# Raw expert weights of seven experts read one place above their own, five pieces split after the last scan

## Chip, cores and metric

One NeuronCore of a Trainium2 chip runs the whole program. The metric is device time in microseconds of one execution, the median over several executions. Lower is better.

## What is computed

Two residual blocks on `x` of shape (4, 512, 512). The first is a state-space scan whose drive is a context tensor and whose gate is the layer-normed `x`. The second is a mixture of experts on the layer-normed result, with a shared expert (1408 hidden) and eight routed experts (352 hidden), two of them chosen for each token:

```python
x = x + tanh(g_xattn[0]) * ssm(ctx_1024, layernorm(x))
h = layernorm(x)
shared = (silu(h @ sh_gate_w.T) * (h @ sh_up_w.T)) @ sh_down_w.T
combine = top2(softmax(h @ router_weight.T))        # weights of 2 of 8 experts, each token
out = sigmoid(h @ shared_gate_w.T) * shared
for e in range(8):
    gate, up = split(h @ gate_up_proj[e].T)
    out = out + (silu(gate) * up @ down_proj[e].T) * combine[:, e:e+1]
x = x + tanh(g_ffn[0]) * out
```

## The kernel before, in words

Every engine has its own program, written out by hand, and they meet only at semaphores. What stands in one engine's program is done in that order, so a wait holds everything behind it. The work goes by batch row (four of them, `B = 4`).

While row `bb` is scanned (`scanning`), TensorE does the gate and up products of the shared expert for row `bb - 1`. After the scan comes a part (`between`) in which the scanned row is normalised and routed while TensorE does the 11 down products of row `bb - 1` (`CH = 11` chunks of the shared expert). After the last scan, `between(3)` has nothing ahead to prepare: it holds the down products of row 2, the mean, the variance and the router of row 3, and four `turn`s that transpose row 3 to token rows.

Then comes the closing part (`closing`, L756): the shared expert of row 3 by itself. For each chunk c TensorE does 24 up matmuls (L670) and 12 down matmuls (L692), in the order up(0), up(1), down(0), up(2), down(1), up(3) and so on, to up(10), down(9), down(10). The split weights of a chunk come back from DRAM: `load_up(c)` (L387, 512 KB) into one of two slots, and `load_down` (L392, 256 KB). Beside it GpSimd scatters a list of tokens by expert into DRAM, 32 indirect DMAs of four bytes for each of 128 partitions (L1659), reads the list back (L1662), and, when VectorE has made `listed` of it (L1577, L1580), gathers the token rows of the first tiles (L1669).

Last comes the expert loop: 39 tiles of 128 tokens, each with the weights of one expert out of the big buffer `land` (seen as `wall`, one place of XW/2 = 4352 four-byte columns for each expert). TensorE enters it when all pieces are split (`experts_lo` at 24), VectorE's `finish(3)` is done (`fin_ok`) and the first gathered rows have landed (`turn_x`).

The expert weights reach `wall` in 24 pieces (`PIECES`), three for each expert: two of 704 KB (`x_up`) and one of 768 KB (`x_down`). SyncE loads a raw piece (`load_piece`, L399). ScalarE writes its high half (`split_piece`, L1014, an ACTIVATE at L1021) and VectorE its low half (`low_piece`, L1436, at L1439). For an expert below `EARLY` the raw piece is put into `land`, one place above the expert's own, and the splits of that expert wait until all three of its pieces have landed (`arrived`, L297). A raw piece of any other expert goes to one of the two halves of `w32`, by turns, so that its load waits until the piece two before it is split (`next_piece`, L403). The table `beside_chunk` says how many pieces are split beside each chunk of the closing part, on ScalarE behind `both(c)` (tanh and high half of the hidden row), on VectorE behind `chunk(c)`.

SyncE's queue decides the order of all this. In `between(3)` it loads pieces 0 to 2 between the loads of down chunks 6 and 7 (L498) and pieces 3 to 5 at its end (L508). In the closing part it does, for each chunk: `load_up(c + 2)` after u_ready, one piece, `load_down(c + 2)` after `down(c)`, further pieces. Beside chunk 0 it puts pieces 6 to 10 in a row after `down(0)`, with `load_up(3)` behind them.

Of the kernel before, what the change touches and what calls it, by code (L numbers as in the profile page):

```python
# [38 lines left out]
B, L, DI = 4, 512, 512  # L39
# [3 lines left out]
E, I_MOE, I_SH = 8, 352, 1408  # L43
# [21 lines left out]
HC = HS / (2 * WS * WS)  # L65
EARLY = 3
AT_ONCE = 6
# [43 lines left out]
def program(nc, x_nat, x_t, ctx_t, g_xattn, g_ffn, win_t, conv_w, conv_b, xproj_t, dt_t, dt_b, a_log, d_skip,  # L111
# [9 lines left out]
    with ExitStack() as ctx:  # L121
# [196 lines left out]

        beside_chunk = [2, 3, 3, 3, 2, 2, 2, 2, 2, 2, 1]
        split_by = [sum(beside_chunk[:c + 1]) for c in range(CH)]  # L320
        assert split_by[-1] == PIECES


# [25 lines left out]
        def _(sp):  # L349
# [49 lines left out]
            def load_piece(j):  # L399
                e, src, cols, at, step, raw = piece(j)  # L400
                sp.dma_start(raw, src).then_inc(early_in[e] if e < EARLY else raw_in[j % 2], 16)

            def next_piece(j):  # L403
                sp.wait_ge(s["experts_lo"], j - 1)
                load_piece(j)

# [76 lines left out]
            def between(bb):  # L483
                b = bb - 1
                ahead = bb + 1 < B
                if ahead:
                    load_xn(bb + 1)
                else:
                    sp.wait_ge(s["prod_ready"], SL * B)
                for c in range(4, 7):  # L490
                    next_down(b, c)
                if ahead:
                    store_bc(bb + 1)
                    load_bc(bb + 1, 0)
                    load_bc(bb + 1, 1)
                else:
                    for j in range(AT_ONCE // 2):
                        load_piece(j)  # L498
                for c in range(7, CH - 1):
                    next_down(b, c)  # L500
                sp.wait_ge(s["down_done"], CH * b + 8)
                load_up(1)
                next_down(b, CH - 1)

            for bb in range(1, B):
                scanning(bb)
                between(bb)
            for j in range(AT_ONCE // 2, AT_ONCE):  # L508
                load_piece(j)

            b = B - 1
            sp.wait_ge(s["down_done"], CH * b)
            load_down(b, 0)
            load_down(b, 1)
            store_base(b - 1)
            store_x16(b)
            for c in range(CH):
                g = CH * b + c
                if c + 2 < CH:
                    sp.wait_ge(s["u_ready"], g + 1)  # L520
                    load_up(c + 2)

                pieces = range(split_by[c - 1] + 2 if c else 0, split_by[c] + 2)
                pieces = [j for j in pieces if 3 * EARLY + 2 <= j < PIECES]
                for j in pieces[:1]:
                    next_piece(j)
                if c + 2 < CH:
                    sp.wait_ge(s["down_done"], g + 1)
                    load_down(b, c + 2)
                for j in pieces[1:]:  # L530
                    next_piece(j)
                if c == 0:
                    sp.wait_ge(s["base_out"], 16 * ET * b)
                    for j in range(AT_ONCE, 3 * EARLY + 2):
                        load_piece(j)

# [27 lines left out]
        def _(pe):  # L564
# [191 lines left out]
            def closing():  # L756
# [11 lines left out]
                for c in range(CH):  # L768
                    if c + 1 < CH and c >= 1:
                        up_of(c + 1)  # L770
                    down(b, c)
                    if c == CH - 4:
                        pe.wait_ge(s["rows_ok"], 1)
                        pe.transpose(ps[1][:, 0:NT], rows_f[:], ident[0:NT, 0:NT]).then_inc(s["list_ps"], 1)
# [96 lines left out]
        def _(act):  # L871
# [142 lines left out]
            def split_piece(j):  # L1014
                e, src, cols, at, step, raw = piece(j)
                arrived(act, j)
                if 0 < e <= EARLY:
                    act.wait_ge(s["experts_lo"], 3 * e)
                if e == E - 1:
                    act.wait_ge(s["base_out"], 16 * ET * (B - 1))  # L1020
                act.activation(wall[:, e, at:at + cols], raw, ACT.Copy, scale=WS).then_inc(s["experts_hi"], 1)  # L1021
# [46 lines left out]
            def between(bb):  # L1068
# [14 lines left out]
                else:  # L1083
                    squares(bb)
                    token_rstd(bb)
                    x_high(bb, range(ET))

            def scanning(bb):
# [30 lines left out]

            for t in range(ET):  # L1120
                rows_out(B - 1, t)
            router_exps(B - 1)
            both(0)
            both(1)

            act.wait_ge(s["lg_ok"], B)
            act.wait_ge(s["xl_ok"], ET * B)
            for c in range(CH):
# [37 lines left out]
        def _(ve):  # L1166
# [341 lines left out]
            def between(bb):  # L1508
# [7 lines left out]
                if ahead:  # L1516
                    convolution(bb + 1, (2, 3))
                    silu_u(bb + 1)
                normed(bb)
                if ahead:  # L1520
# [36 lines left out]
            route_top(B - 1)  # L1557
            route_choice(B - 1)
            finish(B - 2)
            route_weights(B - 1)  # L1560
# [11 lines left out]
            for c in range(CH):  # L1572
                if c >= 2:
                    chunk(c)
                if c == NP - 1:
                    ve.wait_ge(s["listed_in"], 16)
                    ve.tensor_copy(rows_f[:], rows_i[:]).then_inc(s["rows_ok"], 1)  # L1577
                if c == NP:
                    ve.wait_ge(s["list_ps"], 1)
# [157 lines left out]
```

## Time and profile before

| what | value |
|---|---|
| median of 3 runs | 1238.72 us |
| the three runs | 1240.21, 1238.72, 1225.39 us |
| the profiled execution | 1226.36 us |
| its span, first to last instruction | 1224.3 us |
| TensorE busy, share of the span | 1004.7 us, 82% |
| VectorE, ScalarE, GpSimd busy | 856.6, 528.0, 540.9 us |
| expert loop and what follows, from the first expert matmul | 923.5 us to the end |

The profiled execution took 1226.36 us, 2.06 us more than its span. The busy times overlap: no share of an engine says by itself what a change is worth. What counts is which wait ends last in the stretch that the change touches, here from 745 us (end of the last scan) to 923.5 us.

### The profile page before, as it was taken

The page shows a single profiled execution, that of the slowest core. Times are in us where ns is not written, and L with a number is a line of the kernel's source. Part 1 is how long each engine was busy: PE and PEld are TensorE (multiplying, and loading weights), DVE is VectorE, ACT ScalarE, POOL GpSimd, SP SyncE. Part 2 cuts the span into 40 slices and gives each one's busy share as a digit, 9 for nine tenths or more (in the row PEclk, how much of TensorE's full clock was granted, in tenths as well). Part 3 has the DMA queues.
Part 4 walks back from the last instruction along what each step waited for, and adds up shares of the span by engine and source line. Part 5 has one row for each costly group of instructions (what it writes and reads, how often), then busy time and mean ns, then how long its engine had stood idle before and what let it go on. Part 6 is the DMA issues. An engine that isn't in the chain of part 4 may idle for free.

```text
span 1224.3 us, 13899 instructions
## 1 busy us (share of the span) xinstructions
PE 1004.7 (82%) x4476; PEld 488.8 (40%) x4477; DVE 856.6 (70%) x1117; ACT 528.0 (43%) x801; POOL 540.9 (44%) x281
## 2 busy tenths in 40 slices
PE   5456567799999999999998998957788999999920
PEld 1112122444443444444443443523335666666610
DVE  4899997889998789998789995272553333333334
ACT  3664435654435564444655443242433333343300
POOL 0276651378871367890358891166001111111055
PEclk7697888599999999999999999988899999999965
DMA  4355531353312452331343323486664222222267
GB/s 173 140 181 205 175 134 52 98 172 120 111 61 64 155 186 89 122 101 61 123 172 121 120 86 124 173 186 87 241 209 143 86 86 86 86 81 82 60 192 263
DMA packets 54253, 159.28 MB, mean 130 GB/s; under 512 B 8419, under 2 KB 8944, under 8 KB 53184
## 3 DMA queue, kind: packets, MB, share of 16 engines
q1 hardware_dynamic: 47472, 140.06, 34.9%
q0 software_dynamic: 6736, 18.66, 5.4%
q8 instruction: 24, 0.39, 0.1%
q14 instruction: 21, 0.17, 0.0%
HBM read 127.98 MB, written 30.71 MB: 130 GB/s over the span
## 4 chain that ended last, share of the span: by engine, by line
PE 57%; DVE 21%; issue 8%; DMA 5%; ACT 4%; POOL 2%; SPq 0%; DVEq 0%; POOLq 0%; ACTq 0%
PE ps_gu L670 12%; PE acc L794 12%; PE acc L611 9%; PE acc L692 7%; DVE land L1273 7%; PE ps_gu L819 6%; DVE land L1262 5%; POOL land L1676 2%; DMA w<-x_up 2%; DMA wup<-up_split 2%; DVE land L1187 2%; PE ps_gu L580 2%; DVE land L1283 2%; PE ps L782 1%; PE ps L632 1%
## 5 line engine op out<-in xcount | busy, mean ns | idle before, releaser
L1627 POOL TENSOR_TENSOR land<-land 128x1024 f32<-128x1024 f32 x124 | 377.0, 3046 | 210.9 <-DVE land L1247 101.8
L670 PE MATMUL ps_gu<-xh,wup 128*128 128x512 f16 x704 | 222.0, 384 | 48.5 <-DVE mbuf L1360 25.8
L1273 DVE TENSOR_TENSOR_SCAN land<-ps,land 128x512 f32<-128x512 f32 x192 | 226.9, 1209 | 0.4
L959 ACT ACTIVATE ps<-land,amat 128x512 f32<-128x512 f32 x192 | 132.5, 691 | 207.1 <-DVE land L1273 207.1
L611 PE MATMUL acc<-w,ident 128*128 128x512 f32 x384 | 183.8, 601 | 12.8 <-DVE w L1283 12.7
L794 PE MATMUL acc<-land,wup 128*128 x936 | 153.4, 314 | 0.0
L1669 POOL DMA_INDIRECT xst<-x_dram,listed x39 | 37.3, 956 | 243.3 <-PE ps L782 210.2
L670 PE MATMUL ps_gu<-xl,wup 128*128 128x512 f16 x352 | 135.4, 385 | 0.0
L670 PEld LDWEIGHTS ps_gu<-xh,wup 128*128 128x128 f16 x704 | 69.6, 99 | 159.0 <-issue 69.3
L611 PE MATMUL acc<-land,ident 128*128 128x512 f32 x128 | 77.5, 742 | 63.5 <-DVE land L1283 63.5
L1283 DVE TENSOR_TENSOR w<-land 128x1024 f32<-128x1024 f32 x96 | 117.5, 1224 | 3.9 <-PE acc L611 1.3
L611 PEld LDWEIGHTS acc<-w,ident 128*128 128x128 f32 x384 | 72.8, 192 | 84.0 <-issue 53.0
L794 PEld LDWEIGHTS acc<-land,wup 128*128 128x128 f16 x936 | 88.9, 98 | 41.1
L1462 DVE COPY wup<-ps 128x768 f16<-128x768 f16 x39 | 21.8, 558 | 106.0 <-PE ps L808 106.0
L819 PE MATMUL ps_gu<-land,wup 128*128 x351 | 82.1, 379 | 0.8 <-DVE wup L1462 0.8
L1639 POOL TENSOR_TENSOR xl<-land,xh 128x512 f16<-128x512 f32 x16 | 18.7, 1195 | 121.3 <-ACT xh L979 121.3
L611 PEld LDWEIGHTS acc<-land,ident 128*128 128x128 f32 x128 | 26.0, 224 | 114.9 <-DVE land L1283 94.5
L692 PE MATMUL acc<-wdown,land 128*128 128x512 f16 x252 | 61.6, 400 | 1.3 <-DVE land L1301 1.0
L1036 ACT ACTIVATE hhi<-mbuf 128x352 f16<-128x352 f32 x39 | 19.4, 497 | 88.8 <-DVE mbuf L1452 88.8
L1659 POOL DMA_INDIRECT list_dram<-token,pos x32 | 37.9, 1185 | 43.0 <-DVE past L1428 33.6
L670 PEld LDWEIGHTS ps_gu<-xl,wup 128*128 128x128 f16 x352 | 34.7, 99 | 48.6 <-issue 17.4
L1676 POOL DMA_INDIRECT land<-y_dram,pos x32 | 32.5, 1017 | 38.7 <-DMA y_dram<-wdown 29.3
(179 smaller groups left out, 1467.6 us busy)
## 6 DMA issues: line engine op xcount, KB each, us to landing
land<-bc_dram SPq DMA_DIRECT2D x32, 1024.0 KB, 5.6
wup<-up_split SPq DMA_DIRECT2D x44, 512.0 KB, 3.4
y_dram<-wdown SPq DMA_DIRECT2D x39, 256.0 KB, 2.0
w<-w_raw SPq DMA_DIRECT2D x11, 768.0 KB, 5.2
wdown<-down_split SPq DMA_DIRECT2D x32, 256.0 KB, 2.7
w<-x_up SPq DMA_DIRECT2D x10, 704.0 KB, 5.5
up_split<-wup SPq DMA_DIRECT2D x11, 512.0 KB, 2.6
land<-x_up SPq DMA_DIRECT2D x6, 704.0 KB, 6.2
```

The costliest lines, as they stand in the source:

```text
L611: last = pe.matmul(acc[:, e, :], ident[:], slots[:, e % 2, n, :], start=False, stop=(n == 1 and u >= SL - ET), skip_group_check=True)
L670: last = pe.matmul(bank[:], wup[:, slot, at:at + P], rhs[:, k, :], start=(n == 0), stop=(n == UPS // 2 - 1), skip_group_check=True)
L692: last = pe.matmul(acc[:, m, :], lhs[:, P * m:P * (m + 1)], down_tile(slot, low), start=(c == 0 and n == 0), stop=(c == CH - 1 and n == 2) ...
L794: last = pe.matmul(bank, xgt[:, slot, (ET * xlow + k) * P:(ET * xlow + k + 1) * P], wall[:, bass.ds(e, 1), at:at + I_MOE].rearrange("p a b ...
L819: last = pe.matmul(ps_y[slot][:], ht[:, slot, (KH * hlow + k) * P:(KH * hlow + k + 1) * P], wall[:, bass.ds(e, 1), at:at + DI].rearrange(" ...
L959: act.activation(ps[n], delta[:, e, :], ACT.Exp, scale=amat[:, e, 2 * t + n:2 * t + n + 1])\
L1262: ve.tensor_tensor_scan(st[:, e % 2, :, :].rearrange("p n l -> p (n l)"), da_bank0[e % 2].rearrange("p n l -> p (n l)"), dbu[:, e % 2, :, ...
L1273: ve.tensor_tensor_scan(st[:, e % 2, n, :], ps[n], dbu[:, e % 2, n, :], 0.0, ALU.mult, ALU.add).then_inc(s["scan_n"], 1)
L1283: ve.tensor_tensor(slots[:, e % 2, :, :], st[:, e % 2, :, :], bc[:, t % 2, 2:4, :], ALU.mult)\
L1627: pool.tensor_tensor(dbu[:, e % 2, :, :], du[:, e:e + 1, :].broadcast_to([P, 2, L]), bc[:, t % 2, 0:2, :], ALU.mult).then_inc(s["dbu_ready ...
L1659: pool.indirect_dma_start(list_dram, rows(ap=pos[:, k, t:t + 1], axis=0), token[:, t:t + 1], None)\
L1676: pool.indirect_dma_start(y_of[k][:, t, :], None, y_dram, rows(ap=pos[:, k, t:t + 1], axis=0))\
```

## The change

`EARLY` goes from 3 to 7: the raw pieces of experts 0 to 6 are all read into `land`, one place above their own, and only those of expert 7 use `w32`. Five pieces are split in `between(3)`. SyncE loads two pieces right after the last scan, four after the load of down chunk 6, three more after the last of row 2, and the rest by a table `loads_after`, without a wait for a split except for the last. The list of tokens is made two steps later (chunks 8, 9 and 10 in place of 7, 7 and 8).

```diff
-EARLY = 3
+EARLY = E - 1
...
-        beside_chunk = [2, 3, 3, 3, 2, 2, 2, 2, 2, 2, 1]
-        split_by = [sum(beside_chunk[:c + 1]) for c in range(CH)]
+        ahead_pieces = 5
+        beside_chunk = [1, 2, 2, 2, 2, 2, 2, 2, 2, 1, 1]
+        split_by = [ahead_pieces + sum(beside_chunk[:c + 1]) for c in range(CH)]
         assert split_by[-1] == PIECES
+        loads_after = {0: (9, 10, 11), 1: (12, 13), 2: (14, 15), 3: (16, 17), 4: (18, 19), 5: (20, 21), 6: (22,), 8: (23,)}
...
-            def next_piece(j):
-                sp.wait_ge(s["experts_lo"], j - 1)
-                load_piece(j)
...
                 else:
                     sp.wait_ge(s["prod_ready"], SL * B)
+                    for j in range(2):
+                        load_piece(j)
                 for c in range(4, 7):
                     next_down(b, c)
...
-                    for j in range(AT_ONCE // 2):
+                    for j in range(2, AT_ONCE):
                         load_piece(j)
...
-            for j in range(AT_ONCE // 2, AT_ONCE):
-                load_piece(j)
-
             b = B - 1
             sp.wait_ge(s["down_done"], CH * b)
             load_down(b, 0)
             load_down(b, 1)
+            for j in range(AT_ONCE, 3 * 3):
+                load_piece(j)
             store_base(b - 1)
             store_x16(b)
             for c in range(CH):
...
                 if c + 2 < CH:
                     sp.wait_ge(s["u_ready"], g + 1)
                     load_up(c + 2)
-
-                pieces = range(split_by[c - 1] + 2 if c else 0, split_by[c] + 2)
-                pieces = [j for j in pieces if 3 * EARLY + 2 <= j < PIECES]
-                for j in pieces[:1]:
-                    next_piece(j)
-                if c + 2 < CH:
                     sp.wait_ge(s["down_done"], g + 1)
                     load_down(b, c + 2)
-                for j in pieces[1:]:
-                    next_piece(j)
-                if c == 0:
-                    sp.wait_ge(s["base_out"], 16 * ET * b)
-                    for j in range(AT_ONCE, 3 * EARLY + 2):
-                        load_piece(j)
+                for j in loads_after.get(c, ()):
+                    if j == 3 * 6:
+                        sp.wait_ge(s["base_out"], 16 * ET * b)
+                    if j == PIECES - 1:
+                        sp.wait_ge(s["experts_lo"], j - 1)
+                    load_piece(j)
...
-                    if c == CH - 4:
+                    if c == CH - 2:
                         pe.wait_ge(s["rows_ok"], 1)
...
-                if e == E - 1:
-                    act.wait_ge(s["base_out"], 16 * ET * (B - 1))
...
                     squares(bb)
+                    split_piece(0)
+                    split_piece(1)
                     token_rstd(bb)
                     x_high(bb, range(ET))
+                    split_piece(2)
+                    split_piece(3)
...
-            for t in range(ET):
-                rows_out(B - 1, t)
+            rows_out(B - 1, 0)
             router_exps(B - 1)
+            rows_out(B - 1, 1)
+            split_piece(4)
+            rows_out(B - 1, 2)
+            rows_out(B - 1, 3)
             both(0)
             both(1)
-
-            act.wait_ge(s["lg_ok"], B)
-            act.wait_ge(s["xl_ok"], ET * B)
...
+                else:
+                    low_piece(0)
+                    low_piece(1)
                 normed(bb)
...
             route_choice(B - 1)
+            low_piece(2)
+            low_piece(3)
+            low_piece(4)
             finish(B - 2)
...
-                if c == NP - 1:
+                if c == NP:
                     ve.wait_ge(s["listed_in"], 16)
...
-                if c == NP:
+                if c == CH - 1:
                     ve.wait_ge(s["list_ps"], 1)
```

ScalarE after the last scan, before. L966 squares the centred row, L971 and L973 (token_rstd) make the reciprocal root of the variance, L979 the high half of the normed row, L991 and L995 the token rows.

```order
L966 ACTIVATE land<-land 128x512 x4
L971 ACT_TABLE_LOAD
L971 ACTIVATE mbuf<-ps,eps 128x512
L973 ACT_TABLE_LOAD
L973 ACTIVATE mbuf<-mbuf 128x512
L979 ACTIVATE xh<-land 128x512 x4
L991 ACTIVATE x1tok<-ps_gu 128x512
L995 ACTIVATE xst<-ps_gu 128x1024
```

The same place in the change, where each line number is five or more lower and L1014 is the split of a piece.

```order
L961 ACTIVATE land<-land 128x512 x4
L1014 ACTIVATE land<-land 128x1408 x2
L966 ACT_TABLE_LOAD
L966 ACTIVATE mbuf<-ps,eps 128x512
L968 ACT_TABLE_LOAD
L968 ACTIVATE mbuf<-mbuf 128x512
L974 ACTIVATE xh<-land 128x512 x4
L1014 ACTIVATE land<-land 128x1536
L1014 ACTIVATE land<-land 128x1408
L986 ACTIVATE x1tok<-ps_gu 128x512
L990 ACTIVATE xst<-ps_gu 128x1024
```

Two splits now stand ahead of the table load and of the root of the variance, and two behind the high half.

SyncE's queue at the start of the closing part, before: from the stores of row 2 on (L415), with L387 the up loads, L392 the down loads, L401 the pieces.

```order
L415 DMA base_dram<-w 128x512 x2
L409 DMA x_dram<-xst 128x4x1024
L387 DMA wup<-up_split 128x2048
L392 DMA wdown<-down_split 128x1024
L401 DMA land<-x_up 128x1408 x2
L401 DMA land<-x_down 128x1536
L401 DMA w<-x_up 128x1408 x2
L387 DMA wup<-up_split 128x2048
L392 DMA wdown<-down_split 128x1024
L387 DMA wup<-up_split 128x2048
```

The same place in the change (L391 the up loads, L396 the down loads, L405 the pieces).

```order
L415 DMA base_dram<-w 128x512 x2
L409 DMA x_dram<-xst 128x4x1024
L391 DMA wup<-up_split 128x2048
L396 DMA wdown<-down_split 128x1024
L405 DMA land<-x_up 128x1408 x2
L405 DMA land<-x_down 128x1536
L391 DMA wup<-up_split 128x2048
L396 DMA wdown<-down_split 128x1024
L405 DMA land<-x_up 128x1408 x2
L391 DMA wup<-up_split 128x2048
L396 DMA wdown<-down_split 128x1024
L405 DMA land<-x_down 128x1536
```

Three pieces in place of five stand ahead of the up load of chunk 3, and two stand ahead of each of the next ones, where there were none ahead of that of chunk 4.

## Rows read from the trace of the kernel before

**Rows 1.** Stretches: length, busy PE, PEld, DVE, ACT, POOL; PEclk, DMA share, GB/s.

```profile
745.50:791.00 45.50, 44.26 (x229) 23.81 (x230) 11.61 (x30) 14.97 (x22) 5.21 (x4) 0.96 0.43 155
784.00:800.00 16.00, 14.80 (x87) 7.74 (x86) 7.92 (x28) 5.04 (x9) 0.00 (x0) 1.00 0.95 352
...
804.25:831.00 26.75, 7.93 (x36) 3.46 (x37) 16.19 (x13) 12.31 (x11) 21.31 (x18) 0.73 0.91 188
831.00:842.00 11.00, 11.00 (x38) 4.43 (x39) 2.07 (x3) 2.48 (x3) 8.52 (x9) 0.73 0.09 23
842.00:863.50 21.50, 15.61 (x72) 6.73 (x70) 8.12 (x7) 5.36 (x6) 7.62 (x7) 1.00 0.92 139
867.30:918.50 51.20, 45.68 (x195) 19.58 (x196) 29.83 (x30) 21.33 (x22) 2.35 (x2) 0.93 0.64 228
923.50:1170.00 246.50, 245.75 (x1816) 155.69 (x1815) 79.26 (x156) 94.96 (x154) 34.01 (x36) 1.00 0.27 84
```

**Rows 2.** Chain of waits that ended last, 807 to 923 us: start us, us, what.

```profile
807.60 23.36 DMA wup<-up_split
...
831.00 8.30 PE ps_gu L670 x24
...
841.89 5.18 PE ps_gu L670 x24
847.07 2.60 PE acc L692 x12
...
867.34 7.20 PE ps_gu L670 x24
...
914.35 4.18 PE acc L692 x12
```

**Rows 3.** Waits of PE from 791 to 924 us: us in total, times, longest.

```profile
PE ps_gu L670 <- DMA wup<-up_split: 21.4, 2, 18.8
PE ps_gu L670 <- DVE mbuf L1360: 8.5, 4, 7.1
PE acc L692 <- DVE hlo L1372: 4.0, 1, 4.0
```

**Rows 4.** SyncE's queue, the issues named in the text: start us, us.

```profile
757.30 0.90 SPq L401 DMA_DIRECT2D land<-x_up  x2
...
804.25 0.32 SPq L392 DMA_DIRECT2D wdown<-down_split  x1
...
807.60 1.07 SPq L387 DMA_DIRECT2D wup<-up_split  x1
```

**Rows 5.** Timeline of ScalarE around the root of the variance.

```profile
754.92 1.28 ACT L971 ACT_TABLE_LOAD   x1
760.37 0.69 ACT L971 ACTIVATE mbuf<-ps,eps 128x512 f32<-128x512 f32 x1 [4.17 <-PE ps L625]
```

**Rows 6.** Timeline of VectorE, the normed row.

```profile
763.03 3.46 DVE L1317 TENSOR_TENSOR land<-land,mbuf 128x512 f32<-128x512 f32 x4 [8.79 <-ACT mbuf L973]
```

**Rows 7.** Timeline of PE from 767.9 us, the router of row 3.

```profile
767.94 3.63 PE L632 MATMUL ps<-land 128*128 128x9 f32 x32
```

**Rows 8.** DMA issues from 757.2 to 757.6 us: KB, us to landing.

```profile
land<-x_up SPq DMA_DIRECT2D x1, 704.0 KB, 4.3
```

**Rows 9.** Source line L1021, splits on ScalarE from 800 us: ns min/median/max.

```profile
L1021 ACT ACTIVATE land<-land x9: 1359/1376/1467, 805.4 to 840.7; 128x1408 f16<-128x1408 f32 x6, 128x1536 f16<-128x1536 f32 x3
```

**Rows 10.** Timeline of GpSimd: first scatter, read of the list, first two gathers.

```profile
803.31 1.15 POOL L1659 DMA_INDIRECT list_dram<-token,pos  x1 [33.58 <-DVE past L1428]
...
863.03 0.58 POOL L1662 DMA_DIRECT2D rows_i<-list_dram  x1 [12.36 <-DMA list_dram<-token,pos]
896.46 1.02 POOL L1669 DMA_INDIRECT xst<-x_dram,listed  x1 [32.85 <-DVE listed L1580]
897.77 1.33 POOL L1669 DMA_INDIRECT xst<-x_dram,listed  x1 [0.30 <-issue]
```

**Rows 11.** DMA issues from 916 to 920 us, the gather among them.

```profile
xst<-x_dram,listed POOLq DMA_INDIRECT x1, 7.3
```

## The prediction

> **What bounds the kernel now.** I looked first at the stretches from the end of the last scan on [rows 1]. The reader is to see three things there. From 745.5 to 791 us PE is busy for 44.26 of 45.50 us: this part is bound by PE, and what holds PE there is paid in full. From 923.5 us on, in the expert loop, PE is busy for 245.75 of 246.50 us, with the same instructions in both kernels: nothing changes there. Between them lies the closing part, and there PE is busy for only 7.93 of 26.75 us in one stretch, 15.61 of 21.50 in another and 45.68 of 51.20 in the last. One chunk is 24 up matmuls of 5.18 us together and 12 down matmuls of 2.60 us [rows 2], 7.78 us; the closing part runs from 791 to 918.53 us and holds 11 of them, 85.6 us of work in 127.5 us. So about 42 us are to be had here at the very most.
>
> Then the chain of waits [rows 2] and the waits of PE [rows 3]. Two waits for an up load make 21.4 us, 18.8 of them before up(3): its load was issued at 807.60 and took 23.36 us. Waits for `mbuf` make 8.5 us, one of 7.1: ScalarE and VectorE stood at a raw piece that had not landed, and tanh and gate of the next chunk stood behind it. 4.0 us are the last chunk's low half, held in the same way. The rest is PE's clock: after the 18.8 us wait 24 up matmuls took 8.30 us for 5.18, and 7.20 after the wait of 7.1 [rows 2]; the granted clock is 0.73 in that stretch [rows 1].
>
> Why did the load take 23.36 us? Not for its own bytes. From 784 to 800 us, with the queue full, the DMA engines move 352 GB/s. From 804.25 to 831 us, also full (share 0.91), they move 188, and from 842 to 863.5 us (share 0.92) 139 [rows 1]. In just this time GpSimd's scatters of the list are in flight, the first at 803.31 us, the last landed before 863.03 [rows 10]. I read this as the scatters slowing the loads.
>
> **The change, part by part.** *Splits between the last scan and the closing part.* Two splits now stand on ScalarE ahead of the root of the variance, and the first waits for all three pieces of expert 0. Piece 2 is issued behind down chunk 6, where piece 0 was issued before, at 757.30 us [rows 4]. That one took 4.3 us to land for 704 KB [rows 8]; 768 KB take 4.7, so it lands at 762.0. Two splits of 1.38 us [rows 9] end at 764.8. The table load, which ran before in the idle time at 754.92 us, now stands behind the splits: 1.28 us, 766.1. The root then takes what it took, 760.37 to 763.03 us, so 2.66 us, and the normed row 3.46 us [rows 5, 6]: 768.7, then 772.2 us. PE's router needs it and started at 767.94 us [rows 7]. PE waits 4.2 us, and I add 0.8 us for a lower clock after it (12 down matmuls took 4.18 us for 2.60 after the last wait of 4.0 us [rows 2, 3]; the bounds are 0 and 1.6). Sum: +5.0 us, on the path. The splits of pieces 2 to 4 lie behind the high half and beside the 11 down products; they cost nothing, as ScalarE is busy for 14.97 of 45.50 us there [rows 1]. If that cover were gone, each would cost 1.4 us.
>
> *Loads in the closing part.* Down(0) ended at 804.25 us, when SyncE's next load went out [rows 4]; now at 809.3. Before, 256 KB of down weights, pieces 6 to 10 (four of 704 KB and one of 768, 3584 KB) and 512 KB of up(3) were issued from there on and had landed at 830.96 us: 4352 KB in 26.7 us, 163 KB/us. Now three pieces stand ahead: 256 + 2176 + 512 = 2944 KB, 18.1 us, and up(3) starts at 827.4 us instead of 831.0. But the other pieces have only moved behind it. Ahead of up(4) come 256 + 1408 + 512 = 2176 KB, ahead of up(5) 256 + 1472 + 512 = 2240 KB, ahead of up(6) again 2240. Each needs 13.3 to 13.7 us at that rate, and PE only 7.78 us a chunk. The queue does not run dry: down(2) ends at about 837, before up(4) has landed at 840.7. So until the scatters have landed, the closing part is bound by the loads: 9600 KB in 58.9 us, and up(6) starts at 868.2 us. Before it was 867.34 [rows 2]. The waits for `mbuf` become waits for up loads, and nothing is won up to here.
>
> *After the scatters.* Here the gain lies. Five up and six down products are left, 25.9 + 15.6 = 41.5 us, and 2.0 us for the clock after a wait, as at 867.34: 43.5 us, against 51.2 before. The raw pieces no longer wait for a split to free `w32`, and a load of 2240 KB at 352 GB/s takes 6.5 us, under the 7.78 of PE. Down(10) ends at 911.7 us instead of 918.53, 6.8 us earlier.
>
> *The list, made later.* `listed` is now made beside the last chunk, so the gathers start when the last low half is done, 2.7 us before the end of down(10): 909.0 us, with 0.7 us for copy and wake-up (an estimate), the second 1.31 us later [rows 10], at 911.0. A gather took 7.3 us to land beside the base loads [rows 11], and an up load of 704 KB without any scatter 4.3; I take 5.5. Then about 1 us of transposes, an estimate: 917.5 us. The other way, down(10) and `finish`, took 923.5 - 918.5 = 5.0 us: 916.7. So 0.8 us of the gain are lost, with bounds of 0 and 2.6.
>
> Sum against the profiled execution: +0.9 us up to up(6) (the 5.0 of the splits among it), -7.7 after it, +0.8 at the end: -6.0. 1226.36 us becomes 1220.4. The runs shown stand at two levels, 1225.4 and about 1239, and the profiled one is at the lower; the median is at the upper. Against it the same -6.0 gives 1232.7, which I predict.
>
> Bounds of the rate: 188 GB/s (184 KB/us, the first stretch whole) gives up(6) at 861.5, up(7) at 873.3 and down(10) at 907.0 us, in all -10.7. The other end is rival C.
>
> **The rivals.** *B, the loads run at full rate.* The Trainium skill (DMA: Bandwidth & Descriptors, "Queues, rings and completion order") says that each DMA engine takes turns between the queues that have work, at packet borders; by it a few small scatters would cost the loads next to nothing. As a mechanism of this kernel: the slow stretches came from what was queued, not from the scatters, and are gone. At 344 KB/us the 2944 KB land 8.6 + 2.3 us after 809.3, at 820.2 us, and from there PE is bound by itself: 8 x 5.18 + 9 x 2.60 + 2 = 66.8 us, down(10) at 887.0, -31.5, with the end -30.7: 1195.7 us by the profiled execution. Against it: two full queues at 188 and 139 GB/s [rows 1], both beside scatters. The same page ("Specifications") says that transfers under 512 B are done as read-modify-write; the scatters are of four bytes, and with that rule the trace agrees.
>
> *C, slower: scatters and loads hold each other up.* In the second stretch, 842 to 863.5 us, the rate was 139 GB/s, 136 KB/us [rows 1]. Before, the DMA engines were nearly idle from 831 to 842 us (share 0.09 [rows 1]), so the scatters could catch up; now the queue is never dry, and they may go on until 880 us. Then 9600 KB take 70.6 us, up(6) starts at 879.9, down(10) ends at 923.4, 4.9 us later than before, with the end 5.7: 1232.1 us by the profiled execution, 1244.4 by the median. It decides from a rate under 148 KB/us, where up(6) starts after 874.2 us. For it: the read of the list waited 12.36 us for its last scatter [rows 10]. Against it: the rate from 804.25 us on, when the queue was full too.
>
> *D, the change does not do what it says:* some of the splits wait for pieces of an expert that are issued late (piece 12 needs 14), as all three must have landed. But piece 14 stands ahead of up(5), and its split behind both halves of chunk 4, so it would cost what the up load costs anyway.
>
> **How the numbers follow.** Forecast 0.55, B or a good part of it 0.20, C 0.25; D is within these. A difference of 2%, about 24.5 us, is what a measurement of this kernel can tell from no change. Of B I put 0.14 beyond that (its full form is -30.7), of C 0.05. Faster 0.14, same 0.81, slower 0.05. Range: from part of B, -22 on the lower level, 1204, to C with 1 us more on the upper level, 1246. The forecast alone goes from 1215.7 (-10.7 on the lower level) to 1236.7 (-2 on the upper).
>
> **What would show it.** Right: PE waits about 4 us ahead of L632's router; up(3) starts near 827 us, with three waits of 3 to 5 us for up loads behind it; no wait of ScalarE for a raw piece after the scatters; five chunks of 7.8 us at the end; under 200 GB/s while the scatters are in flight. Wrong: up(6) before 860 us (B) or after 874 (C), a closing part with no waits for up loads, or a first gather that lands more than 2 us after `finish`.

## The result and the profile after

The changed kernel takes 1236.43 us (median of 20 runs, 1230.56 to 1242.51), the kernel before 1230.72 in as many (1225.16 to 1240.21): ratio 1.0046 [1.0027, 1.0066]. It is slower by half a per cent, clear of the noise. I had forecast half a per cent faster. Two of the three runs known beforehand lay high in the old kernel's spread. The profiled execution took 1230.56 us with a span of 1228.5, before 1226.36 and 1224.3: 4.2 us more.

The chain of waits of the changed kernel, from the end of the last scan on (start us, us, what):

```profile
757.30 4.19 DMA land<-x_down
...
771.64 6.64 PE ps L627 x32
...
813.09 19.42 DMA wup<-up_split
...
832.55 7.49 PE ps_gu L665 x24
...
843.99 21.83 DMA wup<-up_split
...
865.87 7.90 PE ps_gu L665 x24
873.76 2.59 PE acc L687 x12
876.35 5.18 PE ps_gu L665 x24
...
916.27 6.71 DMA xst<-x_dram,listed
```

PE's timeline at the first up matmul of chunk 4, which the chain does not pass:

```profile
846.49 0.39 PE L665 MATMUL ps_gu<-xh,wup 128*128 128x512 f16 x1 [3.85 <-DMA wup<-up_split]
```

PE's waits from 745 to 930 us (total, times, longest):

```profile
PE ps_gu L665 <- DMA wup<-up_split: 27.1, 5, 10.9
PE ps L777 <- DMA xst<-x_dram,listed: 4.6, 1, 4.6
PE ps L627 <- DVE land L1314: 3.5, 1, 3.5
```

ScalarE's timeline around the root, the last column being idle time and its releaser:

```profile
761.52 2.64 ACT L1014 ACTIVATE land<-land 128x1408 f16<-128x1408 f32 x2 [6.60 <-DMA land<-x_down]
764.18 1.28 ACT L966 ACT_TABLE_LOAD   x1
765.47 0.69 ACT L966 ACTIVATE mbuf<-ps,eps 128x512 f32<-128x512 f32 x1
```

The router of row 3, in the kernel before and then in the changed one (columns as in [rows 1]):

```profile
767.94:771.57 3.63, 3.63 (x34) 3.63 (x33) 0.00 (x0) 0.00 (x0) 1.79 (x2) 1.00 0.22 72
```

```profile
771.64:778.28 6.64, 6.64 (x33) 6.64 (x34) 0.00 (x0) 1.99 (x2) 3.19 (x3) 0.53 0.00 0
```

Stretches of the closing part, and then three short ones inside it:

```profile
811.10:824.00 12.90, 8.11 (x37) 3.44 (x36) 8.58 (x10) 7.13 (x7) 10.41 (x9) 1.00 1.00 235
824.00:840.00 16.00, 7.45 (x25) 3.02 (x26) 3.86 (x3) 1.97 (x2) 12.40 (x12) 0.68 0.82 169
840.00:844.00 4.00, 2.64 (x13) 0.98 (x10) 2.59 (x3) 3.14 (x3) 3.09 (x4) 1.00 0.09 22
844.00:856.00 12.00, 9.51 (x36) 3.86 (x36) 4.15 (x5) 2.38 (x4) 9.34 (x9) 0.86 1.05 164
856.00:866.00 10.00, 0.25 (x2) 0.13 (x2) 3.16 (x2) 1.51 (x2) 0.00 (x0) 0.74 0.75 81
876.35:918.50 42.15, 41.91 (x194) 18.54 (x191) 26.90 (x27) 18.08 (x20) 2.23 (x1) 1.00 0.51 187
```

```profile
816.00:822.00 6.00, 5.69 (x27) 2.37 (x25) 4.45 (x4) 3.20 (x4) 4.78 (x5) 1.00 1.08 335
822.00:826.00 4.00, 0.00 (x0) 0.00 (x0) 2.45 (x2) 1.76 (x2) 3.39 (x3) 1.00 0.63 41
841.60:844.90 3.30, 1.04 (x5) 0.29 (x3) 2.73 (x3) 2.53 (x2) 2.69 (x3) 1.00 0.01 0
```

SyncE's queue (the first pieces behind down(0), up(4)'s load, and the next thing issued after it, 18.6 us later), and then GpSimd's timeline with the first and last scatter and the read of the list:

```profile
811.66 0.91 SPq L405 DMA_DIRECT2D land<-x_up  x2
...
824.11 1.29 SPq L391 DMA_DIRECT2D wup<-up_split  x1
842.67 0.33 SPq L396 DMA_DIRECT2D wdown<-down_split  x1
```

```profile
810.37 1.16 POOL L1662 DMA_INDIRECT list_dram<-token,pos  x1 [35.54 <-DVE past L1425]
...
854.82 0.96 POOL L1662 DMA_INDIRECT list_dram<-token,pos  x1 [0.31 <-issue]
866.46 0.58 POOL L1665 DMA_DIRECT2D rows_i<-list_dram  x1 [10.68 <-DMA list_dram<-token,pos]
```

The last matmul of the last scan starts at 743.97 us in both executions; I call this the end of the last scan, and times can be compared directly. The reader should see five things. First, PE waits 3.5 us ahead of its router, and the router then takes 6.64 us for the 3.63 of [rows 7], at a granted clock of 0.53 instead of 1.00. The closing part starts 7.0 us later: 798.04 against 790.99. Second, the waits for `mbuf` and the low half [rows 3] are gone, but waits for up loads are 27.1 us instead of 21.4. Up(6) starts at 876.35, before at 867.34 [rows 2]: 9.0 us late. Third, from there PE is busy for 41.91 of 42.15 us, where it was busy for 45.68 of 51.20 [rows 1], and down(10) ends at 918.45 us, where it ended before (918.53). Fourth, the list now comes late: PE waits 4.6 us for the first gathered rows, and its first matmul of the expert loop starts 2.8 us later. From there to the end it takes 302.4 us where it took 301.0. So 2.8 and 1.4 make the 4.2 us. The 1.4 has no visible cause in the rows; the experiments' executions have 300.6 to 304.2 us there, so that it is no more than executions differ by. Fifth, the loads beside the scatters are not slow evenly: 335 GB/s from 816 to 822 us, then 41 from 822 to 826 us, with loads queued throughout.

### The profile page after: what moved, and what is told of

The parts are those of the page before. It is cut to its first block, busy times and chain, and to the rows that moved or that the text cites. A ratio compares the mean times of both kernels' runs of the same rounds, so it can differ in the third digit from the quotient of the medians.

```text
span 1228.5 us, 13906 instructions
## 1 busy us (share of the span) xinstructions
PE 1008.4 (82%) x4476; PEld 492.2 (40%) x4477; DVE 857.0 (70%) x1117; ACT 527.8 (43%) x801; POOL 540.2 (44%) x281
## 4 chain that ended last, share of the span: by engine, by line
PE 57%; DVE 21%; issue 8%; DMA 6%; ACT 4%; POOL 2%; SPq 0%; DVEq 0%; POOLq 0%; ACTq 0%
PE ps_gu L665 12%; PE acc L789 11%; PE acc L606 9%; DVE land L1270 7%; PE acc L687 7%; PE ps_gu L814 6%; DVE land L1259 5%; DMA wup<-up_split 4%; POOL land L1679 2%; DVE land L1184 2%; PE ps L627 2%; PE ps_gu L575 2%; DVE land L1280 2%; PE ps L777 2%; PE ps_gu L591 1%
## 5 line engine op out<-in xcount | busy, mean ns | idle before, releaser
L665 PE MATMUL ps_gu<-xh,wup 128*128 128x512 f16 x704 | 223.3, 386 | 45.6 <-DMA wup<-up_split 27.1
L1029 ACT ACTIVATE hhi<-mbuf 128x352 f16<-128x352 f32 x39 | 19.4, 497 | 88.8 <-DVE mbuf L1449 88.8
L1357 DVE SCALAR_TENSOR_TENSOR mbuf<-mbuf,ps_gu 128x512 f32<-128x512 f32 x44 | 30.1, 684 | 33.9 <-ACT mbuf L995 33.5
```

The source lines that it names most:

```text
L665: last = pe.matmul(bank[:], wup[:, slot, at:at + P], rhs[:, k, :], start=(n == 0), stop=(n == UPS // 2 - 1), skip_group_check=True)
```

## The experiments

Ratios are to the kernel before, run on the same chip. In other executions the last scan ends between 744 and 754 us, in a part that the edits leave alone, but for the zero fill of the list in e9, e10 and e16; so I give places as us after that end: "starts" is the closing part's first up matmul (before 47.0, after 54.1), "down(10)" the end of the last down product (174.6, 174.5), "experts" the first matmul of the expert loop (179.3, 182.1). Each place is that of one execution, each ratio that of all. In the diffs, `...` marks lines left out.

### Front and list: are the two costs real, and do they add up?

*e1_splits_late*, the first two splits behind the high half, their low pieces behind the router's choice:

```diff
-                    split_piece(0)
-                    split_piece(1)
                     token_rstd(bb)
                     x_high(bb, range(ET))
+                    split_piece(0)
+                    split_piece(1)
```

> The change with its first two splits moved from ahead of the root of the variance to behind the high half of the normed row (ScalarE), and their low halves to behind the choice of the experts (VectorE). Theory F (the front wait is on the path): the trace of the change has PE idle for 3.5 us ahead of the router and 3 us more in the router at the lower clock, and the closing part starts at 798.0 us instead of 791.0; without it, it starts 7 us earlier, the scatters and loads start as much earlier, and the whole takes 7 us less than the change, about 0.999 of the kernel before. Rival G (the closing part waits for its loads whatever the start): the start moves by 7 us, but the up loads land when they did, and under 2 us are won, 1.003 of before.

*e2_list_early*, reading and making the list beside earlier chunks:

```diff
-                    if c == CH - 2:
+                    if c == CH - 4:
                         pe.wait_ge(s["rows_ok"], 1)
...
-                if c == NP:
+                if c == NP - 1:
                     ve.wait_ge(s["listed_in"], 16)
...
-                if c == CH - 1:
+                if c == NP:
                     ve.wait_ge(s["list_ps"], 1)
```

> The change with the list of tokens made beside chunks 7, 7 and 8 again, as before. Theory L: the 4.6 us for which PE waits for the first gathered rows after the last down product go, and the 5.0 us of the finish behind the last down product stand in their place, so that the expert loop starts 2.5 to 3 us earlier: 1.002 to 1.003 of before. Rival: the list beside chunk 7 waits for the read of the list and holds the chunk; it landed at about 869 us and chunk 7 comes at 892 us, so I give that little. Nothing won would mean that the base loads, not the list, held the gathers.

*e5_both*, the two together:

> The change with both edits that won time alone: the two splits moved behind the high half of the normed row, and the list beside chunks 7, 7 and 8. Measured from the end of the last scan, the first expert matmul came at 179.3 us before, 182.1 in the change, 175.6 with the splits moved, 177.4 with the early list. Theory: the two are separate waits and add up, the first expert matmul at 171 to 173 us, 6 to 8 us earlier than before, 0.994 to 0.996 of before. Rival: with the early list the finish takes the place of the gathers and little is left of the second edit, 0.998.

e1: 0.9996 [0.9970, 1.0021], starts 49.2, experts 175.6. The wait ahead of the router is gone, and the experts start 6.5 us earlier. But the closing part starts only 4.9 us earlier, not 7: the router still takes 4.25 us for 3.63, and the matmuls behind it are slower too, so that 2.2 us of the late start stay. e2: 1.0002 [0.9979, 1.0026], experts 177.4, 4.7 earlier. The wait for gathered rows is gone; 3.5 us without a visible cause stand there, as 3.3 did in the kernel before. Of the 4.7 us, 1.6 lie ahead of down(10) (172.9), where up(5) was already earlier before the edit could act; the list's own price is the other 3.1, from down(10) to the experts. e5: 0.9951 [0.9928, 0.9973], experts 171.5, 10.6 earlier. Both costs are real and add up; without them the change would have won half a per cent.

### Do the scatters slow the loads, and by how much?

*e3_after_no_scatter* and *e4_before_no_scatter* drop the 32 scatters from the one and the other kernel:

```diff
-            for t in range(TT):
-                for k in range(2):
-                    pool.indirect_dma_start(list_dram, rows(ap=pos[:, k, t:t + 1], axis=0), token[:, t:t + 1], None)\
-                        .then_inc(s["scattered"], 16)
-            pool.wait_ge(s["scattered"], 16 * 2 * TT)
```

> The change without the 32 scatters of the list and the wait for them (that part of the computation is left out; the list keeps its zeros, and every tile gathers token 0). Theory S (scatters slow the loads): the loads of the closing part run at over 300 GB/s, up(3) lands about 11 us after down(0), the waits for up loads go from 27 us to under 6, the closing part is 25 to 30 us shorter, 0.98 of before. Rival Q (the queue itself is slow, or the bytes): the rate stays under 200 GB/s and the time within 3 us of the change.

> The kernel before without the scatters and the wait for them (the same part is left out). Theory S: the 18.8 us wait for up(3) falls to 5 to 8 us, the wait of 7.1 us for a late raw piece goes for the most part, 15 to 22 us less than before: 0.982 to 0.988. Beside the run of the change without scatters it tells what EARLY = 7 is worth when nothing slows the loads: I expect the change to be 3 to 10 us faster there in spite of its front wait of 7 us. Rival: no gain between the two, so that the loads one place above bring nothing even then.

*e7_half_scatter* keeps 16 of the 32:

```diff
-                for k in range(2):
+                for k in range(1):
...
-            pool.wait_ge(s["scattered"], 16 * 2 * TT)
+            pool.wait_ge(s["scattered"], 16 * TT)
```

> The change with 16 of the 32 scatters (half of the list is left out and stays zero). If the loads are slow for as long as scatters are in flight, the slow time goes from about 56 to about 28 us, and about half of the 29 us that the change wins without any scatter come: the first expert matmul at 167 to 171 us from the end of the last scan instead of 182, 0.991 to 0.995 of before. If one scatter is as bad as 32 (a state, not a dose), nothing is won.

e3: 0.9851 [0.9803, 0.9898], experts 156.0. e4: 0.9847 [0.9801, 0.9893], experts 153.4. e7: 0.9880 [0.9849, 0.9912], experts 164.8. By these places the scatters cost either kernel 26 us; by the medians it is 24 us for the changed kernel (0.9851 against 1.0046) and 19 for the kernel before. PE's waits for up loads in e3:

```profile
PE ps_gu L665 <- DMA wup<-up_split: 5.2, 5, 2.9
```

What I missed is the comparison of the two. I expected the change to be 3 to 10 us ahead with the loads at full rate, and the medians are the same (1208.35 and 1207.77 us). Its closing part is indeed 9.9 us shorter, 92.1 against 102.0 from its start to the end of down(10). But it starts 7.6 us later, and from down(10) to the experts it takes 9.2 us against 4.4. So the new order of loads is worth about 10 us once nothing slows them, and its own two costs eat all of it. In e7 half the scatters brought over half the gain (17.3 of 26.1 us), more than I expected (11 to 15).

### Can the order of the loads go round it?

*e8_light* is e5 with fewer raw pieces ahead of the first up loads:

```diff
-        beside_chunk = [1, 2, 2, 2, 2, 2, 2, 2, 2, 1, 1]
+        beside_chunk = [1, 1, 1, 1, 2, 3, 3, 3, 2, 1, 1]
...
-        loads_after = {0: (9, 10, 11), 1: (12, 13), 2: (14, 15), 3: (16, 17), 4: (18, 19), 5: (20, 21), 6: (22,), 8: (23,)}
+        loads_after = {0: (9,), 1: (10,), 2: (11, 12), 3: (13, 14), 4: (15, 16, 17), 5: (18, 19, 20), 6: (21, 22), 8: (23,)}
```

> Both edits of the run with both, and fewer raw pieces ahead of the up loads while scatters are in flight: one behind each of down(0) and down(1), two behind down(2) and down(3), three behind down(4) and down(5), and the splits as much later. Theory B (from down(0) to up(5) the closing part is bound by bytes at about 135 KB/us): up(5) needs 5184 KB instead of 7360, so that it starts some 14 to 16 us earlier, up(6) 8 to 12 us earlier, and the whole is 0.985 to 0.988 of before. Rival K (each load pays a delay of its own beside the scatters, however many bytes are queued): up(5) starts within 4 us of where it did, and the time is that of the run with both edits.

e8: 0.9928 [0.9897, 0.9958], experts 169.8, only 1.7 us before e5. Up(5) starts at 103.8 instead of 113.2, 9.4 us earlier. That is neither theory B's 14 to 16 nor rival K's under 4. Up(6) is 5.5 us earlier, and behind it nearly all is given back; that the pieces moved there are the reason is likely, not shown. Fewer bytes ahead of a load help less than their share here.

### What about the scatters slows the loads?

*e6_wide_scatter*, *e11_scatter_256*, *e12_scatter_64* and *e14_scatter_32* scatter rows of 512, 256, 64 and 32 bytes into a tensor of its own. *e15_scatter_4_other* is their control: the same source and a tensor of its own too, with four-byte rows. All of them leave the list at zero, so the gathers read token 0. The edit of e6 (the others have 64, 16, 8 and 1 for the width):

```diff
+    wide_dram = nc.dram_tensor("wide_dram", [NT * P, P], F32, kind="Internal").ap()
...
-                    pool.indirect_dma_start(list_dram, rows(ap=pos[:, k, t:t + 1], axis=0), token[:, t:t + 1], None)\
+                    pool.indirect_dma_start(wide_dram, rows(ap=pos[:, k, t:t + 1], axis=0), ident[:], None)\
```

> The change with the 32 scatters kept in place and number, but each writes rows of 512 bytes into a tensor of its own instead of four bytes into the list (the list is not filled and keeps its zeros; that part of the computation is left out). Theory W (short writes are what slows the loads): with 512 bytes a row the loads go on at over 300 GB/s less the 2 MB of the scatters, PE waits for up loads 5 to 10 us instead of 27, 0.985 to 0.99 of before. Rival I (it is the indirect DMA itself, its queue or its descriptors, whatever the length): 25 us or more of waits for up loads, the time of the change or longer, 1.00 to 1.01.

> As the run with scatters of 512 bytes, which had 7.2 us of waits for up loads and 0.985 of before, but with rows of 256 bytes (the list is left out again). If any write under 512 bytes costs what the four bytes cost, 25 us of waits and 1.00 to 1.005 of before; if the cost falls with the length, something between; if only the very short ones cost, 7 us and 0.985.

> The same with rows of 64 bytes. With a sharp bound at 512 bytes as for four bytes, 1.00 to 1.005 of before and 25 us of waits for up loads; with a bound at 64 bytes or below, 0.985. Together with the run of 256 bytes it tells on which side the change lies.

*e13_four_bytes_apart* keeps rows of four bytes, each 64 bytes from the next:

```diff
+    wide_dram = nc.dram_tensor("wide_dram", [16 * NT * P, 1], I32, kind="Internal").ap()
...
+                ve.tensor_scalar(pos16[:], posf[:], 16.0, None, ALU.mult)
...
-                    pool.indirect_dma_start(list_dram, rows(ap=pos[:, k, t:t + 1], axis=0), token[:, t:t + 1], None)\
+                    pool.indirect_dma_start(wide_dram, rows(ap=pos16[:, k, t:t + 1], axis=0), token[:, t:t + 1], None)\
```

> The change with the scatters still of four bytes each, but 64 bytes apart: the positions are multiplied by 16 and the target is a tensor of its own (the list is left out and stays zero). Theory N (neighbours: tokens of one expert follow each other in the list, so that 16 writes in flight meet in the same 64 bytes of DRAM): apart, they cost no more than rows of 64 bytes, PE waits 5 to 8 us for up loads, 0.98 to 0.985 of before. Theory H (four bytes are short, wherever they go): 25 us or more of waits, 1.00 to 1.01 of before.

> The change with rows of 32 bytes, next to each other, two in 64 bytes (the list is left out). Theory N: two neighbours instead of sixteen, so most of the cost is gone, 5 to 12 us of waits, 0.98 to 0.99. Theory H with a bound between 32 and 64 bytes: 25 us and 1.00.

> A control for the runs with wider rows: four bytes next to each other as in the list, but from the tile and into the tensor that the wide rows used. Both theories: as the change, 25 to 30 us of waits for up loads, 1.00 to 1.01 of before. If it is fast, it was the tensor or the source tile, not the length or the neighbours, and both theories fall.

| Rows | Spacing | Ratio [95%] | PE's waits for up loads, us | Experts |
|---|---|---|---|---|
| after: 4 bytes | 4 | 1.0046 [1.0027, 1.0066] | 27.1 | 182.1 |
| e15: 4 | 4 | 1.0043 [1.0011, 1.0076] | 23.5 | 178.6 |
| e13: 4 | 64 | 0.9856 [0.9819, 0.9892] | 5.9 | 156.2 |
| e14: 32 | 32 | 0.9866 [0.9825, 0.9908] | 6.3 | 156.7 |
| e12: 64 | 64 | 0.9812 [0.9779, 0.9846] | 5.5 | 155.5 |
| e11: 256 | 256 | 0.9826 [0.9789, 0.9862] | 5.7 | 156.0 |
| e6: 512 | 512 | 0.9853 [0.9818, 0.9889] | 7.2 | 157.2 |
| e3: none | | 0.9851 [0.9803, 0.9898] | 5.2 | 156.0 |

The 35 us behind down(0), of e3, e13, e15 in this order, and then of the changed kernel (columns as in [rows 1]):

```profile
812.91:847.91 35.00, 30.65 (x141) 13.54 (x141) 23.46 (x24) 17.29 (x19) 0.00 (x0) 1.00 0.77 286
```

```profile
812.99:847.99 35.00, 30.19 (x140) 13.48 (x140) 23.58 (x23) 17.00 (x18) 28.29 (x23) 1.00 0.77 288
```

```profile
814.29:849.29 35.00, 19.44 (x76) 7.92 (x76) 17.11 (x16) 12.38 (x12) 27.99 (x24) 0.85 0.82 167
```

```profile
811.11:846.11 35.00, 18.18 (x73) 7.45 (x72) 17.10 (x16) 12.37 (x12) 27.69 (x25) 0.85 0.81 168
```

e13 and e15 have the same instructions on GpSimd, the same number of rows and four bytes in each. What differs is the spacing. (The source tile differs too, `token` in e13 and `ident` in e15; but the change itself scatters `token` and is as slow as e15.) Four bytes 64 apart, the rate is 288 GB/s, as if there were no scatters; four bytes next to each other, 167. So neither the scatters by themselves nor the size of a row is the cause, but how close together the rows start (rows of 32 bytes touch as well, and are fast). One thing goes with the spacing in all these runs: the 4992 rows fall into 20 KB of DRAM in the slow ones, and into 160 KB or more in the fast ones. Whether it is the nearest neighbour that counts or how small the whole target is, no run here separates. GpSimd's read of the list also tells it, by its wait for the last scatter to land: 2.97 us in e13, 10.58 in e15.

### Can the gain be had in a kernel that computes everything?

*e9_both_wide_list* (on e5) and *e10_before_wide_list* (on the kernel before) keep the list itself in rows of 512 bytes, first word used. *e16_best* has rows of 64 bytes, e1's edit, and the list made one chunk earlier than in the change. The core of e16 (widths are 128 words in e9 and e10; all three also fill the wider list with zeros while an earlier row is scanned, and not at the start):

```diff
-    list_dram = nc.dram_tensor("list_dram", [NT * P, 1], I32, kind="Internal").ap()
+    list_dram = nc.dram_tensor("list_dram", [NT * P, 16], I32, kind="Internal").ap()
...
-                    pool.indirect_dma_start(list_dram, rows(ap=pos[:, k, t:t + 1], axis=0), token[:, t:t + 1], None)\
+                    pool.indirect_dma_start(list_dram, rows(ap=pos[:, k, t:t + 1], axis=0), token[:, t:t + 16], None)\
...
-            pool.dma_start(rows_i[:], list_dram.rearrange("(t p) o -> t (p o)", p=P)).then_inc(s["listed_in"], 16)
+            pool.dma_start(rows_i[:].rearrange("t (p o) -> t p o", o=1), list_dram[:, 0:1].rearrange("(t p) o -> t p o", p=P), allow_slow_non_contiguous=True).then_inc(s["listed_in"], 16)
...
-                    if c == CH - 2:
+                    if c == CH - 3:
                         pe.wait_ge(s["rows_ok"], 1)
...
-                if c == CH - 1:
+                if c == CH - 2:
                     ve.wait_ge(s["list_ps"], 1)
```

> The run with both edits, and the list scattered in rows of 512 bytes: the token stands in the first four bytes of a row, the rest is whatever follows it on chip, and the list is read back with a stride of 512 bytes. Theory W (only writes shorter than a row of 512 bytes slow the loads) : the closing part is bound by PE, the first expert matmul comes at 146 to 152 us from the end of the last scan instead of 171, and the time is 0.975 to 0.982 of before. The price that I don't know is the read of 4992 single elements: if it takes over 25 us it holds the list beside chunk 7 and gives back what it takes longer; rival: its short pieces slow the loads as the scatters did, 0.985 to 0.99.

> The kernel before with the same wide list and nothing else. Without scatters it was 0.985 of before, so theory W gives 0.983 to 0.988. Set beside the run of the change with both edits and a wide list, it tells what the loads one place above are worth once nothing slows them: I expect 5 to 9 us.

> All that won time in one kernel that computes everything: the change with its two early splits moved, the list scattered in rows of 64 bytes (the token in the first four), and made beside chunks 8, 8 and 9, since the read of single elements took 11.3 us and held chunk 7 for 7.5 us in the run with rows of 512 bytes. That run had its first expert matmul at 155.7 us from the end of the last scan; less 7 to 8 us of the hold and 1 us of the scatters' bytes, 146 to 149 us here, against 179.3 before: 0.973 to 0.978. Rival: the read holds chunk 8 just as well, 0.983.

e9: 0.9835 [0.9807, 0.9864], experts 155.7. e10: 0.9857 [0.9830, 0.9884], experts 158.8. e16: 0.9797 [0.9758, 0.9836], 1200.68 us, experts 148.8. e9 missed its 0.975 to 0.982, and stands 2.3 us before e10 by the medians where I expected 5 to 9. In e9 the read of one word in 512 bytes took 11.3 us, and PE stood for it at chunk 7, in all 7.2 us; in e16 the read took 9.3 us (4.8 in the changed kernel) and held nobody, as the list is made a chunk later. The longest waits of PE in e16 and its read of the list:

```profile
PE ps_gu L668 <- DMA wup<-up_split: 7.0, 4, 3.1
PE ps L780 <- issue: 3.5, 1, 3.5
```

```profile
860.47 2.26 POOL L1669 DMA_DIRECT2D rows_i<-list_dram  x1 [2.70 <-DMA list_dram<-token,pos]
```

e16 is the best of all kernels here, 2.0% under the kernel before; its experts came where I expected them (146 to 149), its ratio a little above (0.973 to 0.978). Spaced rows alone bring e10 1.4%. The other 0.6% is what the change is worth here with its own two costs out of the way, about what e5 shows against the kernel before (0.5%). The two intervals just overlap, and e16 also has the shorter read, so this share is only roughly known.

## Why the prediction was wrong

The sum was -6.0 us on the profiled execution; it came out at +4.2. The step that failed is the second below: how long the loads beside the scatters take. By the prediction's own steps:

- *Splits ahead of the closing part, +5.0.* It was +7.0. The mechanism was right: piece 2 landed after 4.19 us; the splits, the table load and the root followed as written, and PE waited 3.5 us (I had 4.2). The clock term was mis-sized: 0.8 us with a bound of 1.6, where 3.5 us came. I had priced it by 12 down matmuls, and what stands behind this wait is the router, 32 small matmuls, which alone took 3.0 us more.
- *Loads beside the scatters, 163 KB/us, "the queue does not run dry".* Here lies the main error. From the start of the closing part to that of up(6) I had expected a gain of 4.1 us, and there was a loss of 2.0. Up(3) took 21.2 us behind down(0) where I had 18.1, up(4) 13.9 more for 13.3, and up(5) 19.4 where I had 13.7; up(6) then came at PE's own pace, 10.5 for 13.7. From 811.30 us until up(5)'s load landed at 865.82, 7360 KB were issued and landed: 135 KB/us. Nor is 163 the rate of before: it counts the bytes up to up(3) alone, while 768 KB more stood behind them and must have moved for the most part in the same time, as only 23 GB/s came after 831 us [rows 1]. Here are their issues in the kernel before:

```profile
812.25 0.33 SPq L392 DMA_DIRECT2D wdown<-down_split  x1
812.62 0.48 SPq L387 DMA_DIRECT2D wup<-up_split  x1
```

  And the queue did run dry: up(4)'s load was issued at 824.11 us and landed only at 846.4, its bytes had moved by 841.6, and from there to 844.9 us nothing moved at all (0 GB/s), though SyncE had issued the next loads from 842.67 on. Landing came late, and so did the start of the next load. A mean rate of one order of loads was carried over to another, in which PE waits for a landing and SyncE for PE before it issues more; what a single load waits for beside scatters, 19.4 to 22.3 us for 512 KB, was not asked.
- *After the scatters, -7.7.* It was -9.1 (42.1 us for 51.2). The last chunks are as clean as I had said. The 2.0 us that I had put here for the clock came earlier, in up(5), 7.90 us for 5.18.
- *The list, +0.8.* It was +2.9, above my upper bound of 2.6. The first gather was issued at 916.27, not 909.0 us (of this 6.7 is down(10), which came later), and took 6.71 us to land, where I took 5.5; from its landing to the first expert matmul 3.1 us passed, where I had 1. e2 has 3.1 us less there.
- *Beyond the sum* there are 1.4 us in the expert loop. I had nothing there, and they lie within what executions differ by.

By the sign that I had set, up(6) after 874 us, rival C is what came: up(6) started at 876.35, and the profiled time is 1230.56 us for its 1232.1. Its rate was right, 136 KB/us. Its reason was not: the scatters did not go on longer, they took 56 us from first issue to last landing, before 60. Rival B, that the slow stretches came from what was queued, is refuted by e3 and e4. B's thought that a few small scatters cost next to nothing held in e13, where the rows lie 64 bytes apart, and not at a spacing of four bytes. Against B I had set that transfers under 512 B are done as read-modify-write (the Trainium skill, DMA: Bandwidth & Descriptors, "Specifications"), and that the trace agrees. The trace agreed only in that the slow rows were under 512 bytes. Rows of 4, 32, 64 and 256 bytes all are, and e13, e14, e12 and e11 run like no scatters at all; so the length under 512 bytes is not what slows the loads, whether or not such writes are done that way. One slow case had fitted two readings, and I took the one with a number. Of D there was no sign. The change does what it says: the waits for a raw piece, 12.5 us [rows 3], are gone; but behind them stood the landing of the up loads, in both kernels.

Shown is that the scatters slow the loads (e3, e4), that it goes by the spacing of their rows (e13 against e15, with the size of the target changing along with it), and what front and list cost (e1, e2, e5). Only argued is why rows close together are slow: several writes into the same few bytes of DRAM may have to follow one another. Spacings between 4 and 32 bytes were not run, nor four-byte rows close together in groups that are spread over a large target. Why the loads stop and go (335 GB/s, then 41), and whether the small writes hold the DMA engines or only the memory behind them, stays open.

## What to carry to other kernels

Before the order of transfers is tuned, find out why they run below the rate that they reach elsewhere in the same trace: here the order was worth half a per cent, the cause of the slow rate one and a half to two. A scatter of single words into neighbouring places slowed the loads beside it here from 288 to 167 GB/s; try rows of 32 or 64 bytes, read the list with a stride, and early enough for the slower read. Where something is moved ahead of a step that PE waits for, count the clock as well as the wait, and look at what follows in small matmuls.

## What the runs showed of the hardware

- 32 scatters of 128 four-byte rows, four bytes apart, held the core's DMA to 167 and 168 GB/s over 35 us; the same rows 64 bytes apart let it run at 288, without scatters 286. Loads of 512 KB took 19.4 to 22.3 us to land beside the first. Within that mean the rate went from 335 GB/s (816 to 822 us) to 41 (822 to 826 us).
- Under such scatters a load can land late: up(4)'s landed at 846.4 us, though nothing moved from 841.6 to 844.9 us.
- Reading 4992 words, one from each row, took 9.3 us with rows of 64 bytes (e16), 10.5 and 11.3 with rows of 512 (e10, e9). The contiguous read took 4.8 in the changed kernel and 2.0 to 5.7 in the other executions.
- A wait of 3.5 us was followed by a router of 6.64 us for 3.63, at a granted clock of 0.53 for 1.00. Without the wait the same router took 4.25 us in e1.
